# Tile inputs transposed two or three to a PSUM bank, and tile steps moved in the first layer's loop

**Profile.** The page is one execution under the profiler, slowest core; times in us unless marked ns, Lnnn a source line. Parts: engine busy times, 40 slices in busy tenths (PEclk is TensorE's granted clock), DMA queues, the critical chain, the costliest instruction groups (busy, mean ns, idle before and its releaser), DMA issues.

```text
span 1896.1 us, 64776 instructions
## 1 busy us (share of the span) xinstructions
PE 1618.6 (85%) x24836; PEld 1234.8 (65%) x24852; DVE 1251.9 (66%) x3599; ACT 1011.7 (53%) x2322; POOL 259.0 (14%) x270
## 2 busy tenths in 40 slices
PE   5999999898888988758889898996888888988766
PEld 3676777676667766627666766665666766667655
DVE  5778878866665666457776767666656767567525
ACT  3566656655654556345456555652565444654345
POOL 0011000100000000111011101101022111220153
PEclk9999999999999989779999999998999999999978
DMA  4334543432122123132222222200212211121344
GB/s 172 139 153 168 218 195 147 161 90 73 60 79 69 46 68 102 33 106 63 57 74 79 64 69 62 79 21 25 70 55 70 65 62 31 56 68 51 107 119 118
DMA packets 97379, 168.04 MB, mean 89 GB/s; under 512 B 15145, under 2 KB 65465, under 8 KB 93882
## 3 DMA queue, kind: packets, MB, share of 16 engines
q1 hardware_dynamic: 87322, 141.82, 22.4%
q0 software_dynamic: 9888, 23.71, 4.3%
HBM read 86.65 MB, written 78.80 MB: 87 GB/s over the span
## 4 chain that ended last, share of the span: by engine, by line
PE 55%; DVE 16%; ACT 13%; issue 10%; SPq 2%; DVEq 1%; DMA 1%; another core or an unknown queue 1%; POOL 0%; POOLq 0%; ACTq 0%
PE psum L1019 5%; PE psum L861 5%; PE psum L895 3%; PE psum L1328 3%; PE psum L1218 3%; ACT pts L1573 3%; PE psum L1044 2%; PE psum L1316 2%; PE psum L1065 2%; PE psum L906 2%; PE psum L1111 2%; PE psum L1008 2%; PE psum L942 2%; PE psum L1243 2%; PE psum L946 2%
## 5 line engine op out<-in xcount | busy, mean ns | idle before, releaser
L1573 ACT ACTIVATE pts<-psum 128x512 f32<-128x512 f32 x192 | 99.1, 602 | 189.5 <-PE psum L1065 189.5
L735 POOL DMA_INDIRECT rows<-h,recA x64 | 64.9, 1014 | 733.0 <-DVE recA L1815 621.4
L906 PE MATMUL psum<-wall,tg 128*128 128x128 f32 (+1 forms) x720 | 108.5, 285 | 23.7 <-DVE tg L1763 13.9
L759 POOL DMA_INDIRECT rows<-xn,recC x32 | 36.6, 1145 | 662.1 <-DVE recC L2276 608.6
L1019 PE MATMUL psum<-wall,xT_s 128*128 128x512 f32 x256 | 118.8, 606 | 0.2
L895 PE MATMUL psum<-txT,wall 128*128 128x128 f32 x864 | 116.8, 278 | 1.0 <-DVE st L2090 0.2
L1177 PE MATMUL psum<-xT_s,wall 128*128 128x256 f32 x512 | 115.7, 379 | 0.0
L906 PEld LDWEIGHTS psum<-wall,tg 128*128 128x128 f32 x720 | 92.6, 195 | 31.8 <-DVE tg L1763 20.4
L895 PEld LDWEIGHTS psum<-txT,wall 128*128 128x128 f32 x864 | 108.9, 196 | 3.4 <-DVE st L2090 1.9
L1177 PEld LDWEIGHTS psum<-xT_s,wall 128*128 128x128 f32 x512 | 96.1, 190 | 13.2 <-issue 0.8
L2083 DVE TENSOR_REDUCE mneg<-psum 128x2 f32<-128x512 f32 x128 | 79.4, 682 | 15.1 <-PE psum L1044 15.1
(11 more groups left out here) (268 smaller groups left out, 4135.6 us busy)
## 6 DMA issues: line engine op xcount, KB each, us to landing
wall<-in_wB SPq DMA_DIRECT2D x84, 384.0 KB
outs<-pbd SPq DMA_DIRECT2D x16, 1024.0 KB, 8.4
mixed_rows<-pbd SPq DMA_DIRECT2D x16, 899.5 KB, 10.4
wall<-in_wD SPq DMA_DIRECT2D x24, 578.0 KB
tx<-rows SPq DMA_DIRECT2D x132, 64.0 KB
rows<-pbd SPq DMA_DIRECT2D x64, 128.0 KB, 1.7
rows<-pbd SPq DMA_DIRECT2D x8, 1024.0 KB, 3.9
outs<-ty SPq DMA_DIRECT2D x108, 64.0 KB, 1.6
```

Source lines behind the costliest of these rows:

```text
L906: last = mm(bank(f"ty{j}")[:, 0:D], hidden[:, h, c, :], w2, start=(c == 0), stop=(c == parts - 1))
L1573: af(pT[:, n, :], bank(f"e{n}"), ACT.Exp, scale=float(HD) ** -0.5).then_inc(*frees(f"e{n}"))
```

**Timings so far.**

| | before |
|---|---|
| median of 3 runs | 1902.6 us |
| profiled execution's own time | 1897.78 us |
| its span in the trace | 1896.1 us |
| mean granted TensorE clock | 0.957 |
| TensorE busy (matmul) | 1618.6 us, 85% |
| VectorE busy | 1251.9 us, 66% |
| ScalarE busy | 1011.7 us, 53% |
| chain that ended last: TensorE, VectorE, ScalarE, issue | 55%, 16%, 13%, 10% |

**Reference program.**

```python
x = L0_attn_x                                  # 16 x 256 x 128
xn = _layernorm(x, axis=-1)
s = _L0_attn_ref(xn, ...)                      # linear attention, 16 heads of 64
g = _silu(_L0_ffn_ref(xn, ...))                # RMS norm, rotary softmax attention, top-2 of 8 experts
x = x + s * g
xn = _layernorm(x, axis=-1)
s = _L1_attn_ref(xn, ...)                      # chunked gated attention, then a GELU block
g = _silu(_L1_ffn_ref(xn, ...))                # top-1 of 8 experts
x = x + s * g
# experts of layer 1:  g = silu(h @ w1.T) * (h @ w3.T);  out += (g @ w2.T) * weight
# experts of layer 2:  relu(x @ W1 + b1) @ W2 + b2
```

**Change tried.** A `tx` use now holds the transposes of a group of tiles: in segments with A and B tiles 0 and 1, tiles 2 and 3, tile 4, tile 5; with B and no A three pairs; with D all three; with F one each, as before. One ScalarE copy takes a group. All the group's loads are waited for ahead of its transposes. In stage A, tile step 3 moves behind the scores (TensorE) and the first division (VectorE), tile step 4 ahead of the transposed scores, tile step 6 on ScalarE ahead of the reciprocal's `inverse(0)`, and the transposes of the scaled input `xr` (`rT`) from the start of stage A to the end of the round that makes it, with VectorE's copy of them (`head_low`). The second division is split in two around `maxima_added(1)`. A round now has 80 uses in AHGBL, 64 in AHG, 72 in CPKBL and 64 in CPDL.

```diff
+def turned_together(stages):
+    if "B" in stages:
+        return ((0, 1), (2, 3), (4,), (5,)) if "A" in stages else ((0, 1), (2, 3), (4, 5))
+    return ((0, 1, 2),) if "D" in stages else tuple((u,) for u in range(tiles_in(stages)[0]))
+def turned_at(stages, u):
+    return next((group for group in turned_together(stages) if group[0] == u), ())
 # uses_in_order, stage A
-        names += ["rT"]
         names += [f"q{j}" for j in range(4)]
...
-        tile_step(3)
         names += [f"num0{j}" for j in range(4)]
         over("oT10", "oT11")
         names += [f"sc{n}" for n in range(8, 12)]
+        tile_step(3)
         names += [f"num1{j}" for j in range(4)]
         over("s0")
         names += ["mT1"]
+        tile_step(4)
         names += [f"e{n}" for n in range(4, 8)]
-        tile_step(4)
...
         names += ["pa1"]
+        if "H" in stages:
+            names.append("rT")
         tile_step(7)
 # TensorE, tile_step
+                group = turned_at(stages, u)
+                for j in group:
...
+                        pe.wait_ge(*given(f"tile{s}_loaded", 1, 32))
+                if group:
                     pe.wait_ge(*emptied(f"tx{u}"))
-                    tr(bank(f"tx{u}")[:, 0:P], tx[:, s, :]).then_inc(*fills(f"tx{u}"))
+                    for j in group:
+                        last = tr(bank(f"tx{u}")[:, (j - u) * P:(j - u + 1) * P], tx[:, j % slots, :])
+                    last.then_inc(*fills(f"tx{u}"))
 # TensorE, attention0
-                pe.wait_ge(*given("xr_ready", 0))
-                pe.wait_ge(*emptied("rT"))
-                for t in range(NT):
-                    last = tr(bank("rT")[:, t * P:(t + 1) * P], xr[:, t, :])
-                last.then_inc(*fills("rT"))
                 pe.wait_ge(*given("xnT_ready", 0))
...
-                pe.wait_ge(*read_out("rT"))
+                pe.wait_ge(*given("h1T_ready", 0))
...
                 weighted(1)
+                head_scaled()
                 tile_step(7)
 # ScalarE, tile_step
+                    src = bank(f"tx{u}")[:, 0:len(group) * P].rearrange("p (s n) -> p s n", n=P)
+                    af(txT[:, u % slots:u % slots + len(group), :], src, ACT.Copy, scale=scale).then_inc(*frees(f"tx{u}"))
 # ScalarE, attention0
+                outputs_turned(1)
                 tile_step(3)
-                outputs_turned(1)
+                tile_step(4)
                 scores_T(1)
-                tile_step(4)
...
+                tile_step(6)
                 inverse(0)
-                tile_step(6)
 # VectorE, attention0
-                dve.wait_ge(*filled("rT"))
-                v.tensor_scalar(xT[:, 1, :], bank("rT")[:, 0:N], cols[:, 0:1], None, ALU.mult).then_inc(*frees("rT"))
                 queries(0)
...
+                divided(0, 0)
+                divided(0, 1)
+                maxima(2)
                 tile_step(3)
-                divided(0)
-                maxima(2)
+                divided(1, 0)
                 maxima_added(1)
-                divided(1)
+                divided(1, 1)
                 linear_output()
+                tile_step(4)
                 choose()
-                tile_step(4)
...
                 weighted(0)
                 sums_moved(1)
+                head_low()
+                tile_step(7)
                 rows_given()
                 weighted(1)
                 dve.wait_ge(*read_out("pa1"))
                 dve.sem_inc(*signals("aT_ready"))
-                tile_step(7)
```

More of the change, by code:

```diff
@@ L53, in tiles_in, with turned_with @@
     return (TB, TB) if "B" in stages else (TD, TD) if "D" in stages else (NTD, TF) if "F" in stages else (0, 1)
+def turned_together(stages):
[4 more added lines that the diff above has]
+    return next((group for group in turned_together(stages) if group[0] == u), ())
+def turned_with(stages, j):
+    return next(f"tx{group[0]}" for group in turned_together(stages) if j in group)
 def uses_in_order(stages):
@@ L60, in tile_step @@
         count = tiles_in(stages)[0]
-        if u < count:
+        if turned_at(stages, u):
             names.append(f"tx{u}")
@@ L153, in uses_in_order @@
         if "H" in stages:
-            names.append("xT")
+            names += ["xT", "rT"]
         first_z()
@@ L182 @@
     "H": {"act_chain": 2, "dve_chain": 6, "ln0_rstd": 1, "ln0_stat": 1, "rms0_rstd": 1, "rms0_stat": 1, "x_ready": 1, "xn_ready": 1,
-          "xnT_ready": 1, "xr_ready": 1, "x_free": 1},
+          "xnT_ready": 1, "h1T_ready": 1, "xr_ready": 1, "x_free": 1},
     "A": {"act_chain": 2, "kr_ready": 1, "kx_ready": 1, "dve_chain": 16, "ek": 4, "eq": 4, "k0_part": 3, "k0_ready": 1, "den_ready": 2, "rden_ready": 2, "q0_part": 3, "q0_ready": 1, "rope_ready": 1, "aT_ready": 1, "o_ready": 2},
@@ L873, in tile_step @@
                     return
-                if u < count:
-                    s = u % slots
+                group = turned_at(stages, u)
+                for j in group:
+                    s = j % slots
                     if "F" in stages:
@@ L881, in tile_step @@
                     else:
-                        pe.wait_ge(*given(f"tile{s}_loaded", u // slots + 1, 32))
+                        pe.wait_ge(*given(f"tile{s}_loaded", 1, 32))
+                if group:
                     pe.wait_ge(*emptied(f"tx{u}"))
-                    tr(bank(f"tx{u}")[:, 0:P], tx[:, s, :]).then_inc(*fills(f"tx{u}"))
+                    for j in group:
+                        last = tr(bank(f"tx{u}")[:, (j - u) * P:(j - u + 1) * P], tx[:, j % slots, :])
+                    last.then_inc(*fills(f"tx{u}"))
                 if 1 <= u <= count:
                     j, s = u - 1, (u - 1) % slots
-                    pe.wait_ge(*read_out(f"tx{j}"))
+                    pe.wait_ge(*read_out(turned_with(stages, j)))
                     pe.wait_ge(*emptied(f"th{j}"))
@@ L957, in head, with head_scaled @@
                 last.then_inc(*fills("xT"))
+            def head_scaled():
+                if "H" not in now["stages"]:
+                    return
+                pe.wait_ge(*given("xr_ready"))
+                pe.wait_ge(*emptied("rT"))
+                for t in range(NT):
+                    last = tr(bank("rT")[:, t * P:(t + 1) * P], xr[:, t, :])
+                last.then_inc(*fills("rT"))
             def gate():
@@ L1440, in tile_step @@
                     af(ty[:, s, :], ty[:, s, :], ACT.Silu).then_inc(*signals("silu_done"))
-                if u < count:
+                group = turned_at(stages, u)
+                if group:
                     act.wait_ge(*filled(f"tx{u}"))
                     scale = cols[:, 1:2] if "B" in stages else 1.0
-                    af(txT[:, u % slots, :], bank(f"tx{u}")[:, 0:P], ACT.Copy, scale=scale).then_inc(*frees(f"tx{u}"))
+                    src = bank(f"tx{u}")[:, 0:len(group) * P].rearrange("p (s n) -> p s n", n=P)
+                    af(txT[:, u % slots:u % slots + len(group), :], src, ACT.Copy, scale=scale).then_inc(*frees(f"tx{u}"))
                 if 1 <= u <= count:
@@ L1988, in head_turned, with head_low @@
                 dve.sem_inc(*signals("xnT_ready"))
+            def head_low():
+                if "H" not in now["stages"]:
+                    return
+                dve.wait_ge(*filled("rT"))
+                v.tensor_scalar(xT[:, 1, :], bank("rT")[:, 0:N], cols[:, 0:1], None, ALU.mult).then_inc(*frees("rT"))
+                dve.wait_ge(*read_out("rT"))
+                dve.sem_inc(*signals("h1T_ready"))
             def head():
@@ L2100, in queries @@
                         ins.then_inc(*signals("q0_ready" if j == 3 else "q0_part"))
[L2102 to L2119, removed]
@@ L2121, in attention0, with divided @@
-                dve.wait_ge(*filled("rT"))
-                v.tensor_scalar(xT[:, 1, :], bank("rT")[:, 0:N], cols[:, 0:1], None, ALU.mult).then_inc(*frees("rT"))
+                def divided(t, pair):
+                    dn = small[:, 304 + 8 * pair:312 + 8 * pair]
+                    for j in (2 * pair, 2 * pair + 1):
+                        dve.wait_ge(*filled(f"num{t}{j}"))
+                        nm = bank(f"num{t}{j}")[:, 0:4 * V0].rearrange("p (a v) -> p a v", v=V0)
+                        den = dn[:, 4 * (j % 2):4 * (j % 2) + 4]
+                        v.tensor_scalar(den, nm[:, :, DH], 1e-6, None, ALU.add).then_inc(*signals("dve_chain"))
+                    dve.wait_ge(*chained("dve_chain"))
+                    v.reciprocal(dn, dn).then_inc(*signals("dve_chain"))
+                    dve.wait_ge(*chained("dve_chain"))
+                    for j in (2 * pair, 2 * pair + 1):
+                        nm = bank(f"num{t}{j}")[:, 0:4 * V0].rearrange("p (a v) -> p a v", v=V0)
+                        ot = o_tok[:, t, 512 * pair:512 * (pair + 1)].rearrange("p (a c v) -> p a c v", a=4, c=2)[:, :, j % 2, :]
+                        rb = dn[:, 4 * (j % 2):4 * (j % 2) + 4].rearrange("p (a o) -> p a o", o=1).to_broadcast([P, 4, DH])
```

(4 more changed lines are left out.)

**Predicted.** TensorE's waits for banks were taken to decide much of a layer-1 tile round; savings of 20 + 13 + 4 + 7 = 44 us, less some 6 us, gave 1864 us, 1838 to 1890 in 8 of 10 cases.

**Effect.** Run time went down by 3.6%.

| | before | after |
|---|---|---|
| median, same chip | 1900.14 us (4 runs) | 1830.8 us (4 runs, 1827.59 to 1835.45) |
| ratio, 95% interval | | 0.9644 [0.9619, 0.9669] |
| profiled execution: time, span | 1897.78, 1896.1 us | 1835.45, 1833.7 us |
| mean granted TensorE clock | 0.957 | 0.965 |
| TensorE / VectorE / ScalarE busy | 1618.6 / 1251.9 / 1011.7 us | 1599.1 / 1250.3 / 1005.7 us |

The kernel is about 68 us faster. TensorE runs the same number of matmuls (24,836 and 24,852 in the records) in 19.5 us less, which is the first sign that more than waiting time went.

The account below looks back on a forecast made before the run.

Parts of the forecast that it names:

- the sum: Whole kernel: 20 + 13 + 4 + 7 = 44 us saved, before some 6 us are taken off.
- 33 us forecast for layer 1's tile rounds: Layer 1's rounds with tiles: about 20 us from six boundaries and 13 us from the middle of the round.
- The 6 us taken off for gains that the next wait swallows: Whole kernel: some 6 us deducted, since VectorE and ScalarE alternate on the chain.
- The boundary: Between layer 1's tile rounds: query products start at 665.7 instead of 668.94; 3.3 us for each of six, about 20.
- The reason given for it: Same boundary: 82 uses of eight banks open on a just-filled bank; 80 uses, with transposes at the end, avoid it.
- The middle of the round: Layer 1's tile rounds: division ahead of the tile step cuts the mask products' 18.4 us wait; 13 us counted.
- the moved fourth tile step would hold ScalarE's exponentials back: Layer 1's tile rounds: fourth tile step ahead of transposed scores delays exponentials; part of the strongest way to a slower time.
- The rounds without tiles: Rotary products wait 13.3 us for the scaled copy, which moves ahead of the row bookkeeping; 4 us counted.
- Layer 2: First product waits 12.3 us for the output record; afterwards for keys read out earlier, a tile product close behind; 7 us.
- The fear that grouped tiles wait for the later load: Tiles turned together wait for the later tile's load; with held exponentials, 3 us in each of twenty rounds.
- The slow time of 1918 us: Whole kernel if exponentials and loads delay twenty rounds, beyond the gains given back; slower had a chance of 0.07.

**Why the prediction was right in direction and wrong in size.**

The main cause of the 68 us is two waits of TensorE in each layer-1 round with tiles, and the lower clock that they brought with them. At the start of a round the scaled input's transposes waited 2.75 us until the last weighted sum of the round before had been read out of their bank; in its middle the mask products waited 2.57 us for VectorE's division. A round fell from 59.14 to 50.45 us. When the old kernel was given useless matmuls inside those waits, with their ends unmoved, a round fell to 55.72 us: 3.4 us of the 8.7 are clock, and the other 5.3 are the waits less what other waits took back.

- **The step that failed is the sum: it had no term for the clock.** It had 5.2 us a round for waits, which is what the waits gave (5.3), and nothing for the matmuls that ran slowly behind them. The clock row of the profile's page, in tenths, shows 9 for nearly all of these rounds, which hides it: a whole round's window shows 0.92 to 0.94, and inside it the query products ran at 0.56 and took 6.5 us against 3.6 at 1.00. At 3.4 us a round the clock is worth about 20 us over six rounds, and 33 us forecast for layer 1's tile rounds became 54.
- **The clock alone does not carry the result out of the range.** It would have brought the forecast of 1864 us to 1844, inside 1838 to 1890. The 6 us taken off for gains that the next wait swallows went the wrong way, and layer 2 gave about 5 us more than its 7; with these the sum comes to 1833, and 1830.8 was measured.
- **The boundary, forecast at 3.3 us for each of six.** The mechanism holds: the round opened on the bank of the last weighted sum, and the scaled input's transposes held the query products back. The stretch from that sum's start to the query products fell from 7.36 to 3.03 us, 4.3 instead of 3.3, and they now wait 0.15 us for the earlier weighted sum's read-out, as forecast. The further 1.0 us was overlooked: the last tile product was taken to end when it always had, but its own wait of 1.33 us went too, because ScalarE now runs a tile step ahead of a reciprocal. ScalarE's part of that product ended 2.3 us behind the last weighted sum's start in the round shown before, and at that start after. With that order as before, and the transposes at the start, the tile product waited 1.23 us again. Putting the whole boundary back cost 5.7 us a round, clock included, with the old wait of 16.6 us in 6.
- **The reason given for it, an even ring and the moved transposes together, was more than is needed.** With the transposes (and ScalarE's order) put back and the ring even a round took 51.55 us; with the ring uneven and the transposes moved 51.33; with the ring uneven and both put back 56.14. Either change alone takes the long wait and the lower clock away; with all of them a round takes 50.45.
- **The middle of the round, forecast at 13 us for seven, 1.9 each.** The stretch from numerators to masks fell from 4.75 to 2.30 us, 2.45. Putting the steps back alone cost 2.6 us a round. Part was paid back. The prediction feared that the moved fourth tile step would hold ScalarE's exponentials back; what came is that the masks of the transposed scores wait 1.2 us for VectorE to empty a tile result's bank, 8.6 us in 7, and that the first scores' masks wait 1.3 us in later rounds where they had waited 0.4.
- **The rounds without tiles, forecast at 4 us:** 38.66 to 38.24 us each, 3.4 in eight, and 1.8 us were lost at the start. The 13.3 us of waiting that the forecast read for these rounds are not all theirs: 5.0 of them stood in the first round with tiles, 4.1 in the very first round, and seven others without tiles held 4.2, about 0.6 each. That the eight rounds' gain comes near the forecast is in part luck.
- **Layer 2, forecast at 7 us for a first product that waits 12.3 us for the output record.** In the one pair of traces it gave 6.6 us; over all eight traces the three kernels with single tiles there took 1049.4 to 1058.3 us and the five with groups 1036.3 to 1048.1, 12 us less in the mean. The mechanism covers half at most: the wait stood only at the end of the seven rounds with three tiles, 1.75 us each, and the stretch of rounds with six tiles, which never had it, gained as much (6.8 against 7.1 us). What gave that half is not shown.
- **The fear that grouped tiles wait for the later load, 3 us in each of twenty rounds,** came true only where a loop opens. In the first round with tiles the transposes waited 7.96 us for loads, 5.83 with single tiles; but a wait of 5.0 us for the scaled input's copy went from just ahead of that place, and with groups and the transposes back the load wait was gone and that 5.0 us stood again. In the first round with three tiles it was 8.16 us, 2.86 with single tiles. The first round with tiles took 60.2 us, against 57.3 with single tiles and 57.4 with groups and the transposes back. The slow time of 1918 us is 60 us on top of the sum of 1858.6, so it keeps the gains; with the gains given back, as its words say, it would have been 1962.

The Trainium skill, "TensorE: Matmul & The Clock Gate", section "HAM oscillation — how this bites in real kernels", describes a loop whose every turn waits and so pays the clock's change every turn. The traces agree for the boundary: the wait stood at the end of every such round of the old kernel, and the rounds ran at 0.92 to 0.94. They add that it need not be every turn, since with the tile steps of the middle put back a wait of 2.39 us brought the lower level in alternate rounds only.

Open: the groups are worth about 14 us by the timed runs (0.9709 of the old kernel's time without them, 0.9636 with them), some 12 of them in layer 2. How these divide between TensorE's waits, the fewer ScalarE copies and the even ring was not tried apart.

**What to carry to other kernels.**

Where a wait is followed by matmuls at a granted clock under 1.00, count the wait and the slow stretch: here the second added two thirds to the first (3.4 us to 5.3). Number a loop's uses of a buffer ring, and look at which use of the last round the next round's first instruction stands behind; either filling the ring evenly or putting another instruction first removes the wait. Look also at who feeds the last product ahead of a wait that you remove: it sets how much of the wait is gained. If a load is needed once for several tiles, look at the first turn after a loop starts, where nothing was loaded ahead.

**What the runs showed of the hardware.**

Extra matmuls in a wait made a kernel faster: 28 more matmuls of no use in each of these rounds (2.40 - 1.09 and 2.50 - 0.71, together 3.1 us of TensorE's time) took the old kernel's time down by 1.1% (0.9891, interval 0.9867 to 0.9916), because the granted clock stayed at 1.00 (2.4 GHz) instead of falling to about half for 4 to 6 us. The same wait of 2.39 us was followed by the lower clock (0.68 over the next 4 us) in every second round of the changed kernel with the middle's tile steps put back, and by a clock of 1.00 in the rounds between, so rounds of 53.7 and 52.1 us took turns with no difference in what they run. Rounds that take turns do not prove the clock: in the changed kernel without groups rounds of 50.5 and 51.9 us did so at 1.00 in both, by a wait for ScalarE.
